# A gated delta-rule layer with a mixture of experts: the Q, K, V and gate projections in f16 parts in place of fp32r parts

### What does this kernel compute?

```python
q = l2norm(jax.nn.silu(h @ Wq).reshape(b, s, H, DK))
k = l2norm(jax.nn.silu(h @ Wk).reshape(b, s, H, DK))
v = jax.nn.silu(h @ Wv).reshape(b, s, H, DV)
beta = jax.nn.sigmoid(h @ Wb)
alpha = jnp.exp(-jnp.exp(A_log) * jax.nn.softplus(h @ Wa + dt_bias))
# per token, state S: S = S*alpha; S = S + k (v - k S) beta; o = q S * scale
gate = (h @ Wg).reshape(b, s, H, DV)
o = rms_norm(o) * o_norm_w * jax.nn.silu(gate)
return o.reshape(b, s, H * DV) @ Wo
```

### What does the change do?

The high and low parts of the weights and of h become f16 instead of fp32r. h is multiplied by 64 (in the factor of the normalisation), and each weight by a power of -1/2 of its mean square. The mean squares come from four ScalarE squares with row sums and one matmul with ones; before, only Wv had one, on VectorE. GpSimd makes the four scales, ScalarE scales each weight and then rounds it to f16, GpSimd makes the low part. The inverse factors (`wun`, one column for each weight) go into the Silu that takes the projection out of PSUM, as a scale from an operand; 1/64 goes into the copy of z.

```diff
-        wh, wl = ([sb(f"{part}_{n}", [P, HD], F32R) for n in ("wq", "wk", "wv", "wg")] for part in ("high", "low"))
+        wh, wl = ([sb(f"{part}_{n}", [P, HD], F16) for n in ("wq", "wk", "wv", "wg")] for part in ("high", "low"))
...
# prologue, GpSimd
-                for i in range(4):
-                    pool.wait_ge(sem("w_high"), i + 1)
-                    g.tensor_tensor(wl[i][:], wraw[i], wh[i][:].bitcast(F32), ALU.subtract).then_inc(sem("w_low"), 1)
-                    pool.wait_ge(sem("w_low"), i + 1)
...
+                pool.wait_ge(sem("wss_ready"), 2)
+                g.tensor_tensor(wscale, wss, mhalf[:, 0:5], ALU.pow).then_inc(sem("wscale"), 1)
+                pool.wait_ge(sem("wscale"), 1)
+                step(g.tensor_tensor(wun[:], wss[:, 0:4], wscale[:, 0:4], ALU.mult))
+                step(g.tensor_tensor(wun[:], wun[:], hinv, ALU.mult))
+                step(g.tensor_tensor(unscale, wss[:, 4:5], wscale[:, 4:5], ALU.mult))
...
                 for i in range(4):
                     pool.wait_ge(sem("w_high"), i + 1)
+                    g.tensor_tensor(wl[i][:], wraw[i], wh[i][:], ALU.subtract).then_inc(sem("w_low"), 1)
                     pool.wait_ge(sem("w_low"), i + 1)
# prologue, VectorE
-                        v.tensor_tensor(r12, rr[1 - k][:, 0:ST], rr[1 - k][:, ST:2 * ST], ALU.mult)
+                        v.scalar_tensor_tensor(r12, rr[1 - k][:, 0:ST], HSC, rr[1 - k][:, ST:2 * ST], ALU.mult, ALU.mult)
...
-                link(v.tensor_tensor(wsq, wraw[2], wraw[2], ALU.mult))
-                v.tensor_reduce(wss, wsq, AX.X, ALU.add).then_inc(sem("wv_rows"), 1)
+                dve.wait_ge(sem("wss_made"), 1)
+                v.tensor_scalar(wss[:, 0:4], bank[7][:, 0:4], WSC ** -2, 1e-30, ALU.mult, ALU.add).then_inc(sem("wss_ready"), 1)
+                v.tensor_scalar(wss[:, 4:5], bank[7][:, 2:3], D / VSC, 1e-30, ALU.mult, ALU.add).then_inc(sem("wss_ready"), 1)

                 dve.wait_ge(sem("z_ready"), NG)
...
# prologue, ScalarE
                 for i in range(4):
-                    a.copy(wh[i][:], wraw[i]).then_inc(sem("w_high"), 1)
+                    wait(act, sem("w_rows"), i)
+                    a.activation(wsq, wraw[i], ACT.Square, accum_out=wss[:, i:i + 1]).then_inc(sem("w_rows"), 1)
                 act.wait_ge(sem("nz_ready"), 1)
                 a.activation(ez, nz, ACT.Exp).then_inc(sem("ez_ready"), 1)
...
                 a.activation(al, nz, ACT.Exp).then_inc(sem("alpha"), 1)
+                act.wait_ge(sem("wscale"), 1)
+                for i in range(4):
+                    a.activation(wraw[i], wraw[i], ACT.Copy, scale=wscale[:, i:i + 1]).then_inc(sem("w_scaled"), 1)
+                    act.wait_ge(sem("w_scaled"), i + 1)
+                    a.copy(wh[i][:], wraw[i]).then_inc(sem("w_high"), 1)
+                a.activation(vscale[:], wscale[:, 4:5], ACT.Copy).then_inc(sem("vscale"), 1)
# prologue, TensorE
-                nc.tensor.matmul(bank[7][:, 0:1], ones, wss, start=True, stop=True).then_inc(sem("wss_made"), 1)
+                nc.tensor.matmul(bank[7][:, 0:4], ones, wss[:, 0:4], start=True, stop=True).then_inc(sem("wss_made"), 1)
# main stage
-            hTh = c2.enter_context(nc.sbuf_tensor("hTh", [P, 2, P], F32R))
-            hTl = c2.enter_context(nc.sbuf_tensor("hTl", [P, 2, P], F32R))
+            hTh = c2.enter_context(nc.sbuf_tensor("hTh", [P, 2, P], F16))
+            hTl = c2.enter_context(nc.sbuf_tensor("hTl", [P, 2, P], F16))
...
-                        a_.activation(hh(dst, f), ps(name, f), func).then_inc(read(name), 1)
+                        a_.activation(hh(dst, f), ps(name, f), func, scale=scale).then_inc(read(name), 1)
...
-                            take("K", a, f, kbuf, ACT.Silu)
+                            take("K", a, f, kbuf, ACT.Silu, wun[:, 1:2])
# Q, V and the gate likewise, with wun[:, 0:1], wun[:, 2:3], wun[:, 3:4]
...
-                        g.tensor_tensor(hTl[:, k, :], hT[:, k, :], hTh[:, k, :].bitcast(F32), ALU.subtract
+                        g.tensor_tensor(hTl[:, k, :], hT[:, k, :], hTh[:, k, :], ALU.subtract
```

More of the change, by code:

```diff
@@ L37 @@
 VSC = 2.0 ** 18
+HSC = 64.0
+WSC = 2.0 ** 15
 RING = 7
@@ L124, in delta_moe @@
         vscale = sb("vscale", [P, 1])
+        wun = sb("wun", [P, 4])
         mask = [sb(f"mask{i}", [P, P], F16) for i in range(NLV)]
@@ L167, in delta_moe @@
             rmask = cut(1)
-            wsq, wss, ones, unscale = cut(HD), cut(1), cut(P), cut(1)
+            wsq, wss, wscale, ones, unscale = cut(HD), cut(5), cut(5), cut(P), cut(1)
+            hinv = cut(4)
             v3 = lambda a: a.rearrange("p (t h) -> p t h", h=H)
@@ L226, in _ @@
                 step(g.memset(ones, 1.0))
+                step(g.memset(hinv, 1.0 / HSC))
                 for m, v in ((ident16, 1.0), (negid16, -1.0)):
@@ L252, in _ @@
                 g.memset(zrow[0:1, 0:1], 0.0).then_inc(sem("const_all"), 1)
+                pool.wait_ge(sem("small_in"), 80)
+                pool.wait_ge(sem("wss_ready"), 2)
[4 more added lines that the diff above has]
+                step(g.tensor_tensor(unscale, wss[:, 4:5], wscale[:, 4:5], ALU.mult))
+                step(g.tensor_tensor(krt[:], krt[:], unscale.broadcast_to([P, H]), ALU.mult))
+                g.tensor_tensor(kinv[:], kinv[:], unscale.broadcast_to([P, H]), ALU.mult).then_inc(sem("unscale"), 1)
                 for i in range(4):
                     pool.wait_ge(sem("w_high"), i + 1)
-                    g.tensor_tensor(wl[i][:], wraw[i], wh[i][:].bitcast(F32), ALU.subtract).then_inc(sem("w_low"), 1)
+                    g.tensor_tensor(wl[i][:], wraw[i], wh[i][:], ALU.subtract).then_inc(sem("w_low"), 1)
                     pool.wait_ge(sem("w_low"), i + 1)
[L257 to L264, removed]
             @bA.vector
@@ L361, in _ @@
                 v.tensor_copy(tab[:, :, H:2 * H], v3(bank[1][:, 0:TH]))
-                dve.wait_ge(sem("wss_made"), 1)
-                v.tensor_scalar(wss, bank[7][:, 0:1], D / VSC, 1e-30, ALU.mult, ALU.add).then_inc(sem("wss_ready"), 1)
                 dve.wait_ge(sem("unscale"), 1)
@@ L376, in take_z @@
                     act.wait_ge(sem("zp"), g + 1)
-                    a.copy(z[:, bass.ds(g * GRP, GRP), :].rearrange("p t k -> p (t k)"),
-                           bank[4 + f][:, 0:GRP * 2 * H]).then_inc(sem("z_ready"), 1)
+                    a.activation(z[:, bass.ds(g * GRP, GRP), :].rearrange("p t k -> p (t k)"),
+                                 bank[4 + f][:, 0:GRP * 2 * H], ACT.Copy, scale=1.0 / HSC).then_inc(sem("z_ready"), 1)
                 def body(s, k):
@@ L402, in _ @@
                 a.activation(al, nz, ACT.Exp).then_inc(sem("alpha"), 1)
+                act.wait_ge(sem("wscale"), 1)
[4 more added lines that the diff above has]
+                a.activation(vscale[:], wscale[:, 4:5], ACT.Copy).then_inc(sem("vscale"), 1)
+                act.wait_ge(sem("vscale"), 1)
                 for n in ("hT_out00", "hT_out01", "hT_out10", "hT_out11"):
@@ L430, in _ @@
                 make_z(NG - 1, 1, 1)
-                pe.wait_ge(sem("wv_rows"), 1)
+                pe.wait_ge(sem("w_rows"), 4)
                 pe.wait_ge(sem("const_all"), 1)
-                nc.tensor.matmul(bank[7][:, 0:1], ones, wss, start=True, stop=True).then_inc(sem("wss_made"), 1)
+                nc.tensor.matmul(bank[7][:, 0:4], ones, wss[:, 0:4], start=True, stop=True).then_inc(sem("wss_made"), 1)
                 pe.wait_ge(sem("alpha"), 1)
@@ L826, in body, with take @@
                     q = 1 - p
-                    def take(name, t, f, dst, func=ACT.Copy):
+                    def take(name, t, f, dst, func=ACT.Copy, scale=1.0):
                         act.wait_ge(made(name), at(name, t, f))
-                        a_.activation(hh(dst, f), ps(name, f), func).then_inc(read(name), 1)
+                        a_.activation(hh(dst, f), ps(name, f), func, scale=scale).then_inc(read(name), 1)
                     def take_blocks(which, lv, dst, part):
@@ L882, in Qt @@
                             wait(act, sem("qsq"), a)
-                            take("Q", a, f, qbuf, ACT.Silu)
+                            take("Q", a, f, qbuf, ACT.Silu, wun[:, 0:1])
                     def qsq():
@@ L893, in Vt @@
                             wait(act, read("KS"), at("KS", a - 2, f))
-                            take("V", a, f, vbuf[q], ACT.Silu)
+                            take("V", a, f, vbuf[q], ACT.Silu, wun[:, 2:3])
                     def GTt(f):
@@ L898, in GTt @@
                             wait(act, sem("sgr"), a - 1)
-                            take("GT", a, f, gbuf[q], ACT.Silu)
+                            take("GT", a, f, gbuf[q], ACT.Silu, wun[:, 3:4])
                     def KTe(f):
```

### Where does the old version spend its time?

One profiled execution on the slowest core, in us unless ns is written; L12 is line 12 of the kernel. 1 busy time (PEld: TensorE's weight loads), 2 busy tenths in 40 slices (PEclk: granted clock), 3 DMA queues, 4 the chain that ended last, 5 costly groups with the idle time before them and its releaser, 6 DMA issues. The chain is left out here.

```text
span 2476.5 us, 71107 instructions
## 1 busy us (share of the span) xinstructions
PE 2268.3 (92%) x24726; PEld 2002.0 (81%) x24726; DVE 1823.7 (74%) x3536; ACT 1512.5 (61%) x3169; POOL 1872.0 (76%) x1657
## 2 busy tenths in 40 slices
PE   6389999999999999999999999999999985984787
PEld 6278888888888888888888888888888884882454
DVE  7567777777777777777777777777777764665988
ACT  2256666666666666666666666666666652552344
POOL 5478888888888888888888888888888853322565
PEclk9999999999999999999999999999999997996899
DMA  5000000000001000000000000001000002331122
GB/s 179 25 22 25 24 23 23 23 23 23 23 25 31 25 23 23 23 23 23 23 23 23 23 23 23 23 26 32 24 23 23 22 6 72 106 103 42 52 71 59
DMA packets 117091, 88.93 MB, mean 36 GB/s; under 512 B 6602, under 2 KB 108114, under 8 KB 117043
## 3 DMA queue, kind: packets, MB, share of 16 engines
q1 hardware_dynamic: 108434, 84.12, 11.2%
q10 hardware_dynamic: 8448, 4.20, 0.6%
q0 software_dynamic: 160, 0.02, 0.0%
HBM read 67.07 MB, written 21.23 MB: 36 GB/s over the span
## 5 line engine op out<-in xcount | busy, mean ns | idle before, releaser
L594 PE MATMUL bank<-arena 128*128 128x128 f32 (+1 forms) x7168 | 934.5, 275 | 2.2 <-ACT arena L830 0.8
L830 ACT ACTIVATE arena<-bank 128x512 f32<-128x512 f32 (+1 forms) x1280 | 707.8, 597 | 338.1 <-PE bank L625 217.9
L594 PEld LDWEIGHTS bank<-arena 128*128 128x128 f32 (+1 forms) x7168 | 801.1, 178 | 22.3 <-issue 18.3
L1113 DVE TENSOR_TENSOR arena<-bank,mask 128x512 f16<-128x512 f32 x256 | 177.0, 691 | 166.9 <-PE bank L616 164.6
L616 PEld LDWEIGHTS bank<-arena 128*128 128x128 f16 x5632 | 228.5, 98 | 53.6 <-issue 19.3
L616 PE MATMUL bank<-arena 128*128 128x64 f16 x5632 | 259.0, 193 | 3.0 <-ACT arena L830 2.1
L625 PE MATMUL bank<-ident,arena 128*128 128x128 f32 x1536 | 226.7, 278 | 32.2 <-POOL arena L1220 12.6
L625 PEld LDWEIGHTS bank<-ident,arena 128*128 128x128 f32 x1536 | 174.2, 143 | 45.7 <-issue 16.7
L920 ACT CAST Tp<-bank 128x64 f16<-128x64 f32 x384 | 83.7, 218 | 200.0 <-PE bank L661 200.0
L1599 POOL TENSOR_TENSOR arena<-arena 128x1024 f32<-128x1024 f32 x64 | 124.5, 1958 | 105.8 <-ACT arena L1707 101.0
L838 ACT CAST arena<-bank 128x512 f16<-128x512 f32 x256 | 149.8, 586 | 63.3 <-PE bank L616 62.0
(11 more groups left out here) (277 smaller groups left out, 5626.1 us busy)
## 6 DMA issues: line engine op xcount, KB each, us to landing
alb<-scratch_al SPq DMA_DIRECT2D x64, 512.0 KB, 3.9
arena<-in_L_attn_x SPq DMA_DIRECT2D x8, 512.0 KB, 3.9
scratch_hT<-arena ACTq DMA_DIRECT2D x16, 256.0 KB, 3.0
hT<-scratch_hT SPq DMA_DIRECT2D x64, 64.0 KB, 3.6
xt<-in_L_attn_x SPq DMA_DIRECT2D x64, 64.0 KB, 1.8
scratch_xp<-xpt SPq DMA_DIRECT2D x64, 64.0 KB, 1.6
arena<-in_L_attn_x SPq DMA_DIRECT2D x16, 256.0 KB, 2.9
arena<-scratch_xp SPq DMA_DIRECT2D x16, 256.0 KB, 3.4
```

Of the source, the lines that this page charges most:

```text
L594: ins = mm(ps(name, f)[:, j * P:j * P + P], lhs(h), rhs(h), start=(j == 0), stop=(j == HH - 1), skip_group_check=True)
L830: a_.activation(hh(dst, f), ps(name, f), func).then_inc(read(name), 1)
L1113: v.tensor_tensor(xm(lv).rearrange("p (h g c) -> p h g c", h=H, c=2 * s)[:, :, :, 0:s], ps(f"X{lv}").rearrange("p (h g c) -> p h g c", h=H ...
```

### How long did it take before?

| | before |
|---|---|
| time, median of 3 runs | 2477.47 us (2474.88 to 2479.79) |
| profiled execution, time | 2478.26 us |
| profiled execution, span | 2476.5 us |
| mean granted TensorE clock | 0.971 of full speed |
| TensorE matmul busy | 2268.3 us (92%) |
| TensorE weight load busy | 2002.0 us (81%) |
| VectorE busy | 1823.7 us (74%) |
| ScalarE busy | 1512.5 us (61%) |
| GpSimd busy | 1872.0 us (76%) |

### What was expected?

The prediction took TensorE to bound the stage that the change acts on. From 2477 us it took 25 us for the stage's gain and added 3 us for the prologue, giving 2455 us, range 2439 to 2474.

### Did it help?

Change in run time: -1.2%.

The change makes the kernel faster: 2448.70 us median (2446.11 to 2450.52, 4 runs) against 2477.83 us before (2474.88 to 2479.79, 4 runs), a ratio of 0.9876 with a 95% interval of 0.9863 to 0.9888, that is 1.2%. The span of the profiled execution falls from 2476.5 to 2448.8 us, the busy time of matmuls from 2268.3 to 2226.8 us, that of weight loads from 2002.0 to 1905.7 us, while ScalarE's rises from 1512.5 to 1555.2 us.

The account below looks back on a forecast made before the run.

Parts of the forecast that it names:

- What bounds the stage: Main stage: TensorE bounds it, busy 496.93 of 500 us, so its savings count until another wait takes their place.
- The gain inside a run: Projection matmuls behind a run's first: f16 saves about 10 ns on each of 18, 0.18 us a tile.
- The gain at the head of a run: First matmuls of six projection runs: up to 98 ns each, 0.59 us; half counted, 0.3 us a tile.
- The waits that come back: Main stage: waits for evacuations take back some of the 31 us saved over 64 tiles, leaving 25 us.
- the slower Silu: Projections' Silu with a scale per partition: would push towards slower, but ScalarE has 30% idle; no size given.
- The prologue: Ahead of the tiles: squares, matmul and reduction cost about 4 us, a 1.86 us scale wait goes; net about +3 us.

### Why was the prediction right about the time, and where its terms were off?

**The main cause.** The f16 type makes TensorE's 24 projection matmuls of a tile shorter, and TensorE is busy 495 of 500 us in the stage. With the type alone put into the kernel before, that kernel took 2431.57 us, a ratio of 0.9826; with everything but the type, 2487.84 us, 1.0063. A gain of 1.7% less a cost of 0.6% is about the 1.2% of the whole change. The prediction was 2455 us, range 2439 to 2474; 2448.7 us came, inside the range, but in part because two errors went opposite ways, as the terms below show.

**What bounds the stage: right.** It was read from busy time by window, 497 of 500 us for TensorE. What the matmuls lost, 0.66 us a tile as counted below, came off the tile, whose period fell by 0.70 us with the type alone.

**The gain inside a run: right in kind, too small.** The prediction took 10 ns for each of 18 matmuls from the means (391 against 382 ns), 0.18 us a tile. Those durations, 0.38 to 0.40 us where the starts stand 0.22 to 0.23 us apart, overlap the next matmul; the distance between starts is the better measure. K's run of six at full granted clock, with the f16 products ahead of it and the matmul behind it, before:

```profile
1013.75 0.40 PE L616 MATMUL bank<-arena 128*128 128x64 f16 x8
1013.98 0.48 PE L603 MATMUL bank<-high_wk,hTh 128*128 128x512 f32 x1
1014.30 0.39 PE L604 MATMUL bank<-low_wk,hTh 128*128 128x512 f32 x1
1014.53 0.40 PE L605 MATMUL bank<-high_wk,hTl 128*128 128x512 f32 x1
1014.76 0.39 PE L603 MATMUL bank<-high_wk,hTh 128*128 128x512 f32 x1
...
1015.46 0.39 PE L613 MATMUL bank<-arena,ident 128*128 128x512 f16 x1
```

and after:

```profile
1002.97 0.40 PE L631 MATMUL bank<-arena 128*128 128x64 f16 x8
1003.20 0.38 PE L618 MATMUL bank<-high_wk,hTh 128*128 128x512 f16 x1
1003.42 0.38 PE L619 MATMUL bank<-low_wk,hTh 128*128 128x512 f16 x1
1003.64 0.38 PE L620 MATMUL bank<-high_wk,hTl 128*128 128x512 f16 x1
1003.85 0.38 PE L618 MATMUL bank<-high_wk,hTh 128*128 128x512 f16 x1
...
1004.50 0.38 PE L628 MATMUL bank<-arena,ident 128*128 128x512 f16 x1
```

Inside a run that is 0.232 us against 0.216 in the mean over 500 to 1500 us, 16 to 17 ns each, for all 24 matmuls and not 18: 0.40 us a tile. It is a cost of the columns: with the middle matmul of each projection cut to 256 of 512 columns, the next start came 0.117 us behind it in fp32r, with the same load of 0.19 us, and 0.109 us in f16.

**The gain at the head of a run: right.** The prediction counted half of 0.59 us. The leader before stands 0.32 us ahead of the second matmul, 0.085 us more than the others; in the three runs that follow f16 work (K, the second halves of Q and V) that is nearly all gained, 0.26 us a tile, and in the three that follow fp32 work almost none, since there an f16 leader starts later: 0.97 us behind the start of the eight fp32 products ahead of Q's first half, where the fp32r leader started 0.89 us behind it. The tile's start-to-start distances show it: the K run with the f16 products ahead of it, 1.71 us before and 1.53 after for six matmuls; the run of Q's first half behind fp32 products, 1.67 and 1.63 for three. The Trainium skill (TensorE: Matmul & The Clock Gate, Weight-path perf modes) states that a fast weight load is used for 128 weights of a type that is not FP32; the trace agrees if fp32r counts as FP32 there, with 98 ns a load in f16 and 190 in fp32r.

Together the type is worth 0.66 us a tile by these two terms, and 0.70 by the tile's period (29.96 us before, 29.26 with the type alone): 43.7 us from the first tile to the last, where the prediction had 31. The term that was too small is the one inside a run, 0.40 us and not 0.18.

**The waits that come back: right in size, wrong in cause.** The prediction gave up 6 of its 31 us to waits for evacuations, and set the slower Silu aside because ScalarE has 30% idle; 6.3 of the 43.7 us came back, and the slower Silu was what brought them. Idle time on average did not help: TensorE waits once a tile for the bank that the Silu of Q's first half empties, 0.19 us already before. The scale from an operand makes that pass 688 ns in place of 598, the wait grows to 0.28 us, and with a constant in place of the operand it went back to 0.19 us and the stage lost 7.3 us of its length. The Trainium skill (ScalarE: Activation LUTs, What ACT_TABLE_LOAD costs) gives about 93 ns for each pointer operand; the trace agrees with 90 ns.

**The prologue: the step that failed.** The prediction had 4 us for the squares less a wait of 1.86 us, which is 2.1 us and was set down as +3; it was +6.7, and for another reason: the prediction let the ScalarE passes and the low parts that move behind the last exponential finish beside VectorE's work at no cost to it. The squares delay the first exponential by 3.1 us, but the last one by only 0.47 us: before, GpSimd made the low parts beside VectorE's first passes behind the first exponential, which took 2.02 and 1.74 us; now, with no low part beside them, they take 0.46 and 0.69 us. After the change GpSimd makes the low parts beside four scans (running products of alpha), which go from 1.37 to 7.03 us, and the product behind them goes from 0.49 to 2.17 us. With GpSimd held back until those were done they were back at 1.37 and 0.49 us, and the first projection came 4.8 us earlier. The Trainium skill (SBUF — State Buffer, SBUF: two separate sides) states that VectorE, in an instruction with two SBUF inputs, shares a port pair with GpSimd, and that the one that starts first holds it for its whole instruction while the other blocks; the trace agrees: four scans, each with two SBUF inputs, took 7.03 us beside GpSimd passes of 2.1 us, and ScalarE's passes beside them did no harm.

The sum: -37.4 us in the stage (-25 predicted), +6.7 ahead of it (+3 predicted), and +3.0 behind it, most of it in code that did not change; together -27.7 us, which is what the profiled span lost. The stage's larger gain and the prologue's larger loss partly made up for each other, and so far the closeness of the total was luck.

### What carries over to other kernels?

Cost a matmul that is one of a run by the distance between starts in the timeline, not by the mean duration of its group, and look at what stands ahead of the run before counting its first weight load. A longer ScalarE pass is free only if no matmul waits for that very pass: look for the line of TensorE's waits, however short, before calling an engine slack. When work moves to GpSimd or in time on GpSimd, look at which VectorE instructions will then run beside it.

### What did the runs show of the hardware?

- At full granted clock (2.4 GHz), over 500 to 1500 us, a matmul of 512 columns inside a run stands 0.232 us from the next in fp32r and 0.216 in f16. At a granted clock of 0.50 (1.2 GHz), in the gate's projections of the first tile, both took 0.425 us: before, 113.38 to 115.08 us for four distances; after, 119.99 to 121.70 us. Shortly before, TensorE had stood idle for 7.8 us (before) and 7.0 us (after), waiting for GpSimd. The extra time of fp32r is therefore not a fixed number of TensorE's cycles. What it is, the operand's path or another, no run here tells. In the first tile's K projections, too, both types were 0.425 us apart, though the rows show a granted clock of 1.00 there (before 96.30 to 98.70 us, after 103.00 to 105.60); that is not explained.
- An fp32r load of 0.19 us fits behind 256 columns without a gap that the timeline shows (0.117 us from start to start). The second matmul of an fp32r run stands 0.085 us further behind the leader than the others behind theirs, and in f16 it does not. In K's run the second load begins at 1014.07 us, 0.09 us after the leader, and lasts 0.19 us, and the second matmul starts at 1014.30 us; that the load is what holds it is read from these times and was not tested by itself.
- The longer Silu made the way from the first tile to the last 7.3 us longer in f16 and only 3.0 us with fp32r parts, although TensorE's wait grew alike, from 11.3 us (before) and 11.6 us (f16 with the constant) to 16.7 us in both, summed from 130 us to the stage's last tiles. The remaining 2 us either way are not explained.
